# Decoder layer on one core: the attention of half 1 is put elsewhere in TensorE's order, with the transposes, roundings and PSUM banks around it

### What does this kernel compute?

```python
def fp8_scaled(v):                      # one scale per row
    s = max(abs(v), axis=1) / 448
    return fp8(v / s), s                # gate, up and down weights, and both FFN inputs

x = x + attn(layernorm(x), weight_qkv) @ weight_proj.T        # causal over the axis of 4, 16 heads, 4 kv heads
q = ctx @ Wq.T + bq;  k = ctx @ Wk.T + bk                     # ctx (4, 256, 128)
x = x + layernorm(x) @ softmax(q @ k.T).T                     # (4, 256, 256) probabilities
qx, sx = fp8_scaled(layernorm(x))
g, u = qx @ qw_gate.T, qx @ qw_up.T                           # 704 columns, each with its scales
qt, st = fp8_scaled(silu(g) * u)
x = x + (qt @ qw_down.T) * scales
```

### What does the change do?

On PE the down weights' transposes go between the cross transposes, the attention of half 1 follows the mix of half 0, both projections of half 1 come before the gate weights' transposes, the transposes of half 1's x1 come before the up weights', and "mix(1, 0)" and "up(1)" come before "gate(2)". On DVE the gate weights' rounding is cut in two, with add_cross(0) and statistics(2, 0) between the halves, and "z_scales(0)" goes ahead of the up weights' sums. On ACT the order follows that of PE, x1 of half 1 is copied out before the weights, and one tile of z_val goes from POOL to ACT. The PSUM banks of the transposes are others.

```diff
@@ -150,7 +150,8 @@
         QT_BANK, DOWN_BANK = 6, 7
         X1_BANKS = [(6, 7), (4, 5)]
         XM_BANKS = [(0, 1), (6, 7)]
-        QX_BANKS = [(6, 7), (4, 5)]
+        QX_BANKS = [(0, 1), (4, 5)]
+        DOWN_T_BANKS, WEIGHT_BANKS = (4, 5), [(2, 3), (4, 5)]
         QKV_BANKS = [(0, 1, 2, 3), (2, 3, 4, 5)]
 
 
@@ -161,6 +162,7 @@
         wgu_in = [sem("gate_in"), sem("up_in")]
         wd_in = [sem("wd_tile0_in"), sem("wd_tile1_in")]
         w_row_stored, wsb_in = sem("w_row_stored"), sem("wsb_in")
+        gate_summed, z_val0_ready = sem("gate_summed"), sem("z_val0_ready")
 
         wproj_ordered = sem("wproj_ordered")
         gp_step, consts_ready, tails_ready, probs_x_ready, y_ready = (
@@ -332,7 +334,7 @@
                 gp.wait_ge(z_inv_ready, h + 1)
                 gp.wait_ge(dev_ready, (h + 1) * SEQ)
                 gp.wait_ge(proj_ps, 2 * h + 2)
-                for n in range(h * SEQ, (h + 1) * SEQ):
+                for n in range(max(h * SEQ, 1), (h + 1) * SEQ):
                     gp.tensor_scalar(z_val[:, n, :], dev_sb[:, n, :], z_inv[:, n:n + 1], 1.0,
                                      ALU.mult, ALU.mult).then_inc(z_val_ready, 1)
 
@@ -446,7 +448,7 @@
 
                 pe.wait_ge(w_round, a + 2)
                 for c in range(KC):
-                    b = bank[2 * (1 - a) + c][:, :].bitcast(BF16)
+                    b = bank[WEIGHT_BANKS[a][c]][:, :].bitcast(BF16)
                     for t in range(FT):
                         rows = P if t < FT - 1 else FLAST
                         last = pe.transpose(b[:, t * P:t * P + rows],
@@ -458,7 +460,7 @@
 
                 pe.wait_ge(w_round, 1)
                 for u in range(2):
-                    b = bank[u][:, :].bitcast(BF16)
+                    b = bank[DOWN_T_BANKS[u]][:, :].bitcast(BF16)
                     for j in range(3):
                         for t in range(KC):
                             last = pe.transpose(b[:, j * HID + t * P:j * HID + (t + 1) * P],
@@ -488,9 +490,8 @@
             def gate(n):
                 for k in range(2):
                     if n == 0:
-                        pe.wait_ge(x2_ready, 2)
                         pe.wait_ge(qxT_out, 1)
-                        pe.wait_ge(qwT_out, 6)
+                        pe.wait_ge(qwT_out, 4)
                     else:
                         pe.wait_ge(g1_ready[k], n)
                         if n == 1:
@@ -502,6 +503,9 @@
                     gate_or_up(n, 0, k).then_inc(gate_ps, 1)
 
             def up(n):
+                if n == 0:
+                    pe.wait_ge(qxT_out, 2)
+                    pe.wait_ge(qwT_out, 6)
                 for k in range(2):
                     if n >= 1:
                         pe.wait_ge(t_ready, 2 * (n - 1) + k + 1)
@@ -624,36 +628,37 @@
             pe.wait_ge(q_used, 2 * QS)
             pe.wait_ge(kv_out, 2 * SEQ)
             scales_T()
-            for q in range(SEQ):
-                cross_T(q)
+            cross_T(0)
+            cross_T(1)
+            down_weights_T()
+            cross_T(2)
+            cross_T(3)
             for u in range(2):
                 pe.wait_ge(probsT_out, 3 + u)
                 residual_T(0, (0, 1), u)
             mix(0, 0)
             mix(0, 1)
             pe.wait_ge(w_row_out, 1)
-            weights_T(0)
-            pe.wait_ge(x2_ready, 2)
-            down_weights_T()
-            pe.wait_ge(qwT_out, 2)
             attention_T(1, (2, 3), 0)
             attention_T(1, (2, 3), 1)
+            pe.wait_ge(qwT_out, 2)
             project(1, 0)
-            pe.wait_ge(qwT_out, 4)
+            project(1, 1)
+            weights_T(0)
+            for u in range(2):
+                residual_T(1, (6, 7), u)
+            pe.wait_ge(x1_out, 4)
             weights_T(1)
-            project(1, 1)
+            pe.wait_ge(x2_ready, 2)
             rounded_T(0, 0, QX_BANKS[0][0])
             rounded_T(0, 1, QX_BANKS[0][1])
             gate(0)
             up(0)
             gate(1)
-            for u in range(2):
-                pe.wait_ge(qxT_out, u + 1)
-                residual_T(1, (6, 7), u)
+            mix(1, 0)
+            up(1)
             gate(2)
-            mix(1, 0)
             mix(1, 1)
-            up(1)
             pe.wait_ge(x2_ready, 4)
             for n in range(1, NT + 1):
                 if n + 2 < NT and n + 2 != SEQ:
@@ -717,9 +722,9 @@
                      bank[s % 2][:, :].rearrange("p (c m) -> p c m", c=CTXT)).then_inc(probsT_out, 1)
 
             def down_weights_out(u):
-                act.wait_ge(qwT_ps, 3 + u)
+                act.wait_ge(qwT_ps, 1 + u)
                 copy(qwdT[:, 3 * u:3 * u + 3, :],
-                     bank[u][:, :].bitcast(BF16)[:, 0:3 * HID].rearrange("p (t o) -> p t o", t=3)
+                     bank[DOWN_T_BANKS[u]][:, :].bitcast(BF16)[:, 0:3 * HID].rearrange("p (t o) -> p t o", t=3)
                      ).then_inc(qwT_out, 1)
 
             def half_T(dst, h, banks, full, done):
@@ -760,14 +765,16 @@
 
             def gate_up_weights(a):
                 for c in range(KC):
-                    act.wait_ge(qwT_ps, 4 * a + c + 1)
-                    copy(qguT[:, c, a, :], bank[2 * (1 - a) + c][:, :].bitcast(BF16)[:, 0:FF]).then_inc(qwT_out, 1)
+                    act.wait_ge(qwT_ps, 2 * a + c + 3)
+                    copy(qguT[:, c, a, :], bank[WEIGHT_BANKS[a][c]][:, :].bitcast(BF16)[:, 0:FF]).then_inc(qwT_out, 1)
 
             def z_over_scale(h):
                 act.wait_ge(dev_ready, (h + 1) * SEQ)
                 act.wait_ge(z_inv_ready, h + 1)
                 for n in range(h * SEQ, (h + 1) * SEQ):
                     magnitude(z_big[:, n, :], dev_sb[:, n, :], z_inv_big[:, n:n + 1]).then_inc(z_big_ready, 1)
+                    if n == 0:
+                        copy(z_val[:, n, :], dev_sb[:, n, :], scale=z_inv[:, n:n + 1]).then_inc(z_val0_ready, 1)
 
             def z_T(h, part, b):
                 act.wait_ge(qxT_ps, 2 * h + part + 1)
@@ -867,20 +874,20 @@
                 cross_out(q)
             half_T(x1T, 0, (0, 1), x1T_ps, x1T_out)
             act.activation(warm[:, :], ones[:, 0:1], ACT.Silu)
-            gate_up_weights(0)
             down_weights_out(0)
             down_weights_out(1)
+            attention_out(1, 0, 2)
             deviations(0)
-            attention_out(1, 0, 2)
             attention_out(1, 1, 3)
+            x1_out_of_psum(1, 0)
             z_over_scale(0)
+            x1_out_of_psum(1, 1)
+            gate_up_weights(0)
             gate_up_weights(1)
-            x1_out_of_psum(1, 0)
             z_T(0, 0, QX_BANKS[0][0])
+            half_T(x1T, 1, (6, 7), x1T_ps, x1T_out)
             z_T(0, 1, QX_BANKS[0][1])
-            x1_out_of_psum(1, 1)
             silu(0)
-            half_T(x1T, 1, (6, 7), x1T_ps, x1T_out)
             silu(1)
             for n in range(NT + 1):
                 if n == 1:
@@ -1028,10 +1035,17 @@
                 step(v.scalar_tensor_tensor(val, big, M_LEAST, val, ALU.max, ALU.add))
                 v.scalar_tensor_tensor(dst, big, M_LEAST, val, ALU.max, ALU.subtract).then_inc(ready, 1)
 
-            def round_gate():
+            def gate_sum():
                 dve.wait_ge(w_big_ready, FT)
-                round_fp8(qgu[:, 0, :], wgu_sb[:, 0].rearrange("p t i -> p (t i)"), w_big[:, 0, :], w_round,
-                          w_val_ready, FT)
+                dve.wait_ge(w_val_ready, FT)
+                val = wgu_sb[:, 0].rearrange("p t i -> p (t i)")
+                v.scalar_tensor_tensor(val, w_big[:, 0, :], M_LEAST, val, ALU.max, ALU.add).then_inc(gate_summed, 1)
+
+            def gate_difference():
+                dve.wait_ge(gate_summed, 1)
+                v.scalar_tensor_tensor(qgu[:, 0, :], w_big[:, 0, :], M_LEAST,
+                                       wgu_sb[:, 0].rearrange("p t i -> p (t i)"),
+                                       ALU.max, ALU.subtract).then_inc(w_round, 1)
 
             def up_sum(k):
                 dve.wait_ge(w_big_ready, 2 * FT)
@@ -1072,7 +1086,8 @@
                 sl = slice(h * SEQ, (h + 1) * SEQ)
                 dve.wait_ge(z_big_ready, (h + 1) * SEQ)
                 big = z_big[:, sl, :]
-                dve.wait_ge(z_val_ready, (h + 1) * SEQ)
+                dve.wait_ge(z_val0_ready, 1)
+                dve.wait_ge(z_val_ready, (h + 1) * SEQ - 1)
                 step(v.scalar_tensor_tensor(z_val[:, sl, :], big, M_LEAST, z_val[:, sl, :], ALU.max, ALU.add))
                 for lo, hi in ((h * SEQ, h * SEQ + 1), (h * SEQ + 1, (h + 1) * SEQ)):
                     v.scalar_tensor_tensor(qx[:, lo:hi, :], z_big[:, lo:hi, :], M_LEAST, z_val[:, lo:hi, :],
@@ -1161,14 +1176,14 @@
             statistics(1, 0)
             probabilities(1)
             weighted_values(1, (1, 2, 3))
-            round_gate()
-
+            gate_sum()
             add_cross(0, 0)
             add_cross(0, 1)
             statistics(2, 0)
+            gate_difference()
+            z_scales(0)
```

(1 more changed line is left out.)

### What did one profiled run look like?

The page is one execution under the profiler, slowest core; times in us unless marked ns, Lnnn a source line. Parts: engine busy times, 40 slices in busy tenths (PEclk is TensorE's granted clock), DMA queues, the critical chain, the costliest instruction groups (busy, mean ns, idle before and its releaser), DMA issues.

```text
span 132.1 us, 1745 instructions
## 1 busy us (share of the span) xinstructions
PE 94.6 (72%) x525; PEld 70.3 (53%) x525; DVE 112.8 (85%) x222; ACT 78.0 (59%) x166; POOL 66.1 (50%) x96
## 2 busy tenths in 40 slices
PE   4748999599999694899994944244659618463980
PEld 4638573489778473799863822131434315132870
DVE  0469699899799999995728799999999999999972
ACT  4057695629469970965743560993596564838650
POOL 6077997876199900049005800777029446283110
PEclk9999999999999999769999999555555995955589
DMA  3999102233000080000000000000000110101012
GB/s 82 267 375 250 40 0 88 71 107 99 0 5 0 2 256 2 5 0 0 0 0 5 0 0 0 0 0 2 0 0 0 40 40 0 45 0 53 29 40 79
DMA packets 6549, 6.54 MB, mean 50 GB/s; under 512 B 1566, under 2 KB 5676, under 8 KB 6540
## 3 DMA queue, kind: packets, MB, share of 16 engines
q1 hardware_dynamic: 5260, 4.99, 12.5%
q0 software_dynamic: 544, 1.44, 3.8%
q10 hardware_dynamic: 736, 0.00, 0.3%
HBM read 5.38 MB, written 1.06 MB: 49 GB/s over the span
## 4 chain that ended last, share of the span: by engine, by line
PE 37%; DVE 22%; issue 14%; POOL 11%; ACT 10%; DMA 3%; SPq 0%; DVEq 0%; ACTq 0%; POOLq 0%
PE bank L411 8%; PE bank L435 5%; POOL wgu_sb L301 5%; ACT w_big L692 4%; PE bank L530 3%; DMA x_sb<-in_x_dram 3%; PE bank L398 3%; DVE t_sb L1100 3%; DVE area L1088 3%; PE bank L483 3%; PE bank L597 3%; PE bank L424 3%; DVE x_sb L1056 3%; DVE t_scale L1112 2%; DVE stats L924 2%
## 5 line engine op out<-in xcount | busy, mean ns | idle before, releaser
L351 POOL TENSOR_TENSOR area<-area,wsb_gu 128x352 f32<-128x352 f32 x16 | 17.2, 1096 | 15.6 <-ACT area L786 15.6
L483 PE MATMUL bank<-qguT,qxT 128*128 128x352 bf16 x64 | 15.5, 391 | 5.2 <-DVE x_sb L1056 3.2
L291 POOL TENSOR_TENSOR rstd<-veps,neg_half 128x4 f32<-128x4 f32 x4 | 4.9, 1237 | 24.4 <-DVE veps L940 24.3
L924 DVE BATCH_NORM_STATS2 stats<-x_sb 128x6 f32<-128x256 f32 x24 | 8.7, 415 | 7.6 <-DMA x_sb<-in_x_dram 4.9
L530 PE MATMUL bank<-qwdT,qtT 128*128 128x256 bf16 x48 | 9.3, 347 | 8.2 <-ACT qtT L689 8.2
L692 ACT ACTIVATE t_big<-t_sb,t_inv 128x704 bf16<-128x704 f32 x8 | 7.0, 880 | 10.9 <-DVE t_inv L1117 10.9
L483 PEld LDWEIGHTS bank<-qguT,qxT 128*128 128x128 bf16 x64 | 7.3, 120 | 10.7 <-DVE x_sb L1056 3.6
L519 PE MATMUL bank<-identb,qt 128*128 128x128 bf16 x48 | 5.5, 273 | 8.6 <-DVE qt L1132 8.5
L411 PE MATMUL bank<-ident,area 128*128 128x128 f32 x80 | 10.9, 304 | 0.0
L530 PEld LDWEIGHTS bank<-qwdT,qtT 128*128 128x128 bf16 x48 | 5.0, 118 | 11.1 <-ACT qtT L689 9.9
L411 PEld LDWEIGHTS bank<-ident,area 128*128 128x128 f32 x80 | 10.8, 220 | 0.1
(11 more groups left out here) (127 smaller groups left out, 256.9 us busy)
## 6 DMA issues: line engine op xcount, KB each, us to landing
out_dram<-x_sb SPq DMA_DIRECT2D x8, 128.0 KB, 1.7
wd_sb<-in_L_ffn_w_down_dram SPq DMA_DIRECT2D x2, 352.0 KB, 6.0
wsb_gu<-scale_rows SPq DMA_DIRECT2D x2, 352.0 KB, 3.7
x_sb<-in_x_dram SPq DMA_DIRECT2D x2, 256.0 KB, 3.8
x_sb<-in_x_dram SPq DMA_DIRECT2D x1, 512.0 KB, 7.2
ctx_sb<-in_ctx_dram SPq DMA_DIRECT2D x1, 512.0 KB, 8.6
wqkv_sb<-n_L_attn_weight_qkv_dram SPq DMA_DIRECT2D x1, 384.0 KB, 5.4
wproj_sb<-_L_attn_weight_proj_dram SPq DMA_DIRECT2D x1, 256.0 KB, 4.5
```

The costliest lines, as they stand in the source:

```text
L351: gp.tensor_tensor(sg[:, n % 2, cols], sg[:, n % 2, cols], wsb_gu[:, 1, cols], ALU.mult).then_inc(sg_scaled, 1)
L483: last = pe.matmul(bank[FFN_BANKS[k][a]][:, 0:FH], qxT[:, n, c, :], qguT[:, c, a, k * FH:(k + 1) * FH], start=(c == 0), stop=(c == KC - 1))
L924: last = v.bn_stats(stats[:, ln, n, :], (x_sb, x1_sb, x2_sb)[ln][:, n, :])
```

### How long did it take before?

| | before |
|---|---|
| median of 3 runs | 133.32 us (132.82 to 135.81) |
| the profiled execution's own time | 133.92 us |
| its span | 132.1 us |
| DVE busy | 112.8 us (85% of the span) |
| PE busy | 94.6 us (72%) |
| ACT busy | 78.0 us (59%) |
| POOL busy | 66.1 us (50%) |
| DVE, tenths in 40 slices of 3.3 us | 0469699899799999995728799999999999999972 |
| PE clock granted, tenths | 9999999999999999769999999555555955995589 |

### What was predicted before the run?

DVE was taken to bound the kernel from about 50 us on. Three waits of 4.56 us removed, less about 0.9 us charged back, net 3.7 us, giving 129.6 us, range 128.0 to 131.6 us.

### What happened to the run time?

The edit saved 2.8% of the run time.

| | before | changed |
|---|---|---|
| median | 133.32 us (132.14 to 135.81, 5 runs) | 129.09 us (128.89 to 129.70, 5 runs) |
| the profiled execution's own time | 133.92 us | 129.70 us |
| its span | 132.1 us | 127.9 us |
| DVE busy | 112.8 us (85%) | 112.4 us (88%) |
| PE busy | 94.6 us (72%) | 94.6 us (74%) |

The ratio is 0.972, with a 95% interval of 0.9668 to 0.9772.

What follows compares the result with a forecast made beforehand.

Steps and rivals of the forecast that it cites:

- The wait for the x1 copies of half 1: Before the FFN, DVE waits 0.16 and 2.40 us for project(1, 1) and its copy; predicted to go entirely.
- The wait ahead of the rounding of x: Before round_z's sum, DVE waits 2.0 us for ACT's scaled copies behind attention; predicted to go entirely.
- The 0.9 us charged back: Loss of about 0.9 us: down transposes delay the mix, and DVE may stand idle at add_cross after one rounding pass.
- the forecast lead of 3.7 us: Net gain of 3.7 us ahead of the FFN, which the FFN loop, bound by DVE, should keep.
- The small waits for GpSimd at the loop's start: Small waits at the start of the FFN loop, predicted to stay; no size given.
- the late copy of the rounded x: Copy for tile 1 to 3, now behind the x1T copies; it may cost some tenths of a us.
- The clock: PE, sparse from about 60 to 66 us, may run up(0), gate(1) and mix(1, 0) at 1.2 GHz; up to 2 us lost.

### Why was the prediction right?

The forecast was 129.6 us, with 128.0 to 131.6, faster; 129.09 us was measured. The outcome came for the reason given, the place of half 1's attention on TensorE. Two terms of the sum were off, one each way, and that they cancel is luck; the kernel's later stretches were not as forecast either.

**What bounds the kernel.** The prediction said that DVE bounds it from 50 us on, that its own work stays, and that only its waits can be won. DVE was busy 112.8 us before and 112.4 after, and the span fell by 4.2 us. This held.

**The wait for the x1 copies of half 1 (0.16 and 2.40 us).** The prediction took it away, because attention directly behind the mix lets both projections end before DVE asks. In the changed trace the projections end about 60.3 us, the copies at 60.9, and the statistics start at 64.42 us without a wait. The main cause of the outcome is this place of attention on TensorE. With VectorE's order of before, the kernel took 129.89 us (129.22 to 130.77) with attention directly behind the mix, and 134.01 us (131.67 to 134.92 in ten executions, beside 133.68 us for the kernel before) with attention put back behind the gate weights' transposes and ScalarE's order following it. The fastest executions of the two lie 2.4 us apart, and the two ranges do not overlap. The effect is wider than the prediction's chain: not only the x1 copies, but gate(0) itself, the FFN's first matmuls, hung on TensorE's backlog. With nothing but the second projection and the x1 copies moved ahead in the kernel before, it took 132.29 us, a gain of only about 1 us (ratio 0.9925, interval 0.9855 to 0.9996), since VectorE then waited 0.87 us for gate(0).

**The wait ahead of the rounding of x (2.0 us).** The prediction took all of it away, as a wait for ACT behind attention. This step failed in part: 0.93 us were left, for a second wait that had stood hidden behind the first. GpSimd's scaled copies had ended at 62.96 us in the trace of before (59.62 and 3.34), 0.3 us ahead of the rounding that waited for ACT. With seven matmuls put into TensorE's idle time ahead of the gate weights' transposes, so that attention met full clock, and nothing else moved, the rounding still waited 1.81 us, now for GpSimd. With the whole change but VectorE's order it waited 1.38 us, as GpSimd had three copies to make instead of four (2.88 us instead of 3.34). In the changed kernel these copies start 2.17 us sooner, but two of the three meet VectorE's weight rounding. GpSimd's work in the changed trace, in the stretch of the up sums, that of the up difference, and behind them (us, busy (x), clock, DMA share, GB/s):

```profile
57.40:59.20 1.80, 1.75 (x1) 1.00 0.00 0
59.20:61.10 1.90, 1.90 (x2) 1.00 0.00 0
61.10:62.00 0.90, 0.72 (x2) 1.00 0.00 0
```

And the same line by its instructions (ns, least, median and most), which shows 1.97 us for two of them and 0.47 for the third:

```profile
L338 POOL TENSOR_SCALAR x_sb<-z_sb,z_inv x3: 473/1964/1972, 57.4 to 61.3; 128x256 f32<-128x256 f32 x3
```

With z_scales behind the up sums, as before, one copy alone met a rounding, and all three took 2.88 us instead of 4.37. So most of what VectorE's new order won in time was paid back here: counted from the gate rounding, the copies start 1.88 us sooner with it, and the rounding of x 0.39 us. The Trainium skill says on the page "SBUF — State Buffer" that a VectorE instruction with two SBUF inputs contends with a GpSimd instruction that reads SBUF (section "Who interferes with whom"), and that the second one to issue fully blocks until the first finishes (section "Summary: rules for kernel authors"). The trace agrees in that each rounding reads two operands from SBUF, and the copy issued behind it took 1.97 us where 0.48 us is its length alone. But the first of the two copies, issued at 57.45 us, was held beyond the end of the first up sum (58.2 us), through the second, which ended at 59.15.

**The 0.9 us charged back.** The prediction expected the down transposes to delay the mix, and VectorE to stand idle at add_cross. This failed. The transposes filled PE's waits for ACT, the mix started at 46.88 us against 47.12 before, and add_cross followed gate_sum at 50.35 us without a wait. On PE the cross transposes behind ACT's copy, and the mix, before and then in the changed kernel:

```profile
44.43 1.13 PE L620 MATMUL bank<-ident,xa_exp 128*128 128x128 f32 x8 [0.86 <-ACT qkT L689]
...
47.12 3.72 PE L435 MATMUL bank<-qkT,z1T 128*128 128x256 f32 x16 [0.20 <-ACT z1T L689]
```

```profile
44.20 1.13 PE L624 MATMUL bank<-ident,xa_exp 128*128 128x128 f32 x8 [0.19 <-ACT qkT L694]
...
46.88 3.72 PE L437 MATMUL bank<-qkT,z1T 128*128 128x256 f32 x16 [0.20 <-ACT z1T L694]
```

The charge of 0.9 us that was not due and the GpSimd wait of 0.93 us that was not foreseen cancel, by luck, so that the forecast lead of 3.7 us at the FFN's start stands beside 3.9 measured (4.06 less the 0.14 before the gate rounding). Of these 3.9 us the waits make 3.63 (4.56 less 0.93); the other 0.3 is not accounted for.

**The first steps of the FFN.** The prediction let the lead stand from there on. In the two traces it grew by 0.77 us up to add_cross of half 1 (8.53 against 7.76 us): the 0.23 us wait for up(1) went, and t_scale took 0.23 us instead of 0.66, as GpSimd's multiplication beside it ended 0.2 us behind its start instead of 0.6. It then shrank by 0.6 us; the cause of that is open. The small waits for GpSimd at the loop's start stayed as forecast (0.34 and 0.37 us). The tenths that the prediction allowed for the late copy of the rounded x did not come on VectorE's path: TensorE waited 0.54 us for it, and VectorE went on at 66.44 us without a wait. Put back to the old order, gate(2) and both mixes ahead of up(1), the kernel took 129.46 us; that is not clear of 129.09.

**The clock.** The prediction counted, outside its sum, up to 2 us lost to half clock in up(0), gate(1) and the first mix. In the changed trace PE had full clock from 44 to 78 us, though it was busy for only 1.36 and 1.16 of 2 us in the stretches from 62 to 66 us. The fear was not idle, since in the kernel with attention late half clock (0.50 of full) fell on 70 to 72 us, and in the one with the old FFN order clocks of 0.60 and 0.55 on 66 to 70 us. The rival reading, that the gain is the half clock which attention no longer meets, fell: with attention at full clock (4.68 instead of 6.31 us) and everything else as before, the kernel took 133.02 us, ratio 1.003 (0.9976 to 1.0085).

### What carries over to other kernels?

When the bounding engine waits for a late start of the next stage, look for the longest piece of work on the other engine that could begin earlier, and move that whole piece into its idle time, ahead of short work that waits for the bounding engine. Behind the wait that a profile names there can be a second one that ends a little sooner, as here; read its end time before the whole wait is counted as gain. A new order on the bounding engine alone can make the kernel slower (137.41 us here, beside 133.34 for the kernel before), because the other engines' fixed orders were laid around the old one.

### What did the runs show of the hardware that was not expected?

- GpSimd's copy of 128x256 f32 takes 0.48 us alone and 1.97 us when it is issued during one of VectorE's two-operand roundings, and the profile counts all of it as busy. Its power of 128x4 elements went the same way: 1.02 us alone, and 2.45 us beside the gate difference of 1.75 us.
- It goes the other way too. VectorE's product for t_scale, 128x2 elements, took 0.23 us in the changed kernel and 0.66 us before, where GpSimd's multiplication beside it ran until 75.91 us and t_scale ended at 75.93. In the changed kernel too the two ended together, at 71.39 and 71.43 us. Over the whole kernel before, this product took 0.22 to 0.90 us.
- From kernel to kernel half clock falls in different places: at 54 to 58 us in the kernel before, at 70 to 72 us and 66 to 70 us in two variants, and before 78 us nowhere in the stretch from 44 us of the changed kernel. The seven matmuls that took 1.6 us off attention gave nothing that can be measured over the executions.
